# Attention elements multiplied in float32 instead of as rounded parts, in a three-part transformer kernel

### What is the reference?

```python
# x (8, 512, 64, 2) -> h (8, 512, 128): four small attentions (query width 8, value width 64) per batch
def _attn(q, k, v, scale):
    scores = jnp.einsum('bld,bmd->blm', q, k) / scale
    w = jax.nn.softmax(scores, axis=-1)
    return jnp.einsum('blm,bmd->bld', w, v)
ecg_out = inter_ecg + alpha * intra_ecg        # pcg_out likewise, with gamma
h = concatenate([ecg_out, pcg_out], axis=-1)
h = concatenate([cls_tok, h], axis=1)          # 513 rows
# eight heads, sigmoid instead of softmax; keys and queries 64 wide, values 16 wide
q = split(x @ Wq) * 64 ** -0.5; k = split(x @ Wk); v = split(x)
logits = jnp.einsum('bhid,bhjd->bhij', q + rel_content_bias, k)
out = jnp.einsum('bhij,bhjd->bhid', sigmoid(logits), v)
h = h + out                                    # x is layernorm(h)
# mixture of 8 experts, 128 -> 512 -> 128, top 2 of a softmax router
h = h + moe(layernorm(h))
```

### Which lines change?

Nothing is split into rounded and remaining parts after exp and tanh any more. ScalarE makes each element once, in float32: exp tiles into a ring xe of four, and tanh tiles two heads at a time, from two PSUM banks T in one instruction of 1,024 columns, into a ring te of eight. Values are plain float32: for tokens one matmul per tile (step av), for heads four matmuls of 32 output columns each, which write the four 32-partition bands of one PSUM bank (step use). The heads' logits come from queries and keys made ahead (steps qp and kp, two heads in the two 64-row halves), three fp32r products over 64 rows per head. The bank M is gone; its steps use the ring W. The weave has other lengths and offsets, and the order of tokens' steps places each av one or two tiles behind its exp.

```diff
-            def use(s):
-                ...
-                h, l_ = eh[:, es, :], el[:, es, :]
-                if kind == "exp":
-                    ...
-                    ins = three(Y[0:C + 1, :], (v1h[:, g, 0:C + 1], v1l[:, g, 0:C + 1]), (h, l_), t == 0, t == LT - 1)
-                else:
-                    ...
-                    values = vz[:, n % 2, t, head, :]
-                    mm(AC[:, head // 4, :], values, h, start=first, stop=False)
-                    ins = mm(AC[:, head // 4, :], values, l_, start=False, stop=last)
-                elif kind == "g":
-                    three(M[:], (mh[:, i, :], ml[:, i, :]), xa, True, True).then_inc(m_ready, 1)
+                elif kind == "qp":
+                    three(w, (wqh[:, tile(i)], wql[:, tile(i)]), xa, True, True).then_inc(w_ready, 1)
+                elif kind == "kp":
+                    three(w, (wkh[:, tile(i)], wkl[:, tile(i)]), xa, True, True).then_inc(w_ready, 1)
                 elif kind == "tanh":
-                    h, t = divmod(i, LT)
-                    wait(pe, g_ready, n * H + h + 1)
-                    three(w, (xa[0][:, tile(t)], xa[1][:, tile(t)]), (gh[:, h % 2, :], gl[:, h % 2, :]), True, True
-                          ).then_inc(w_ready, 1)
+                    pair, j, t = n * LT * PAIRS + i, i // 8 * 2 + i % 2, i % 8 // 2
+                    wait_read(pe, ("qp", j, n))
+                    wait_read(pe, ("kp", j, n))
+                    wait(pe, te_ready, pair)
+                    for part, (kp, qp) in enumerate(((kh, qh), (kh, ql), (kl, qh))):
+                        for r in range(2):
+                            head = slice(r * DK, (r + 1) * DK)
+                            ins = mm(T[:, r, :], kp[head, j, tile(t)], qp[head, j, :], start=part == 0, stop=part == 2)
+                    ins.then_inc(logits_in, 1)
+                elif kind == "use":
+                    ...
+                    wait(pe, te_ready, 2 * group + 2)
+                    ...
+                    for j in range(H // HALVES):
+                        band = slice(j * ROWS, (j + 1) * ROWS)
+                        ins = mm(AC[band, :], vz[:, n % 2, t, H // HALVES * k + j, :], te[:, (4 * group + j) % TRING, :],
+                                 start=t == 0, stop=t == LT - 1)
+                    ins.then_inc(te_used, 1)
+                elif kind == "av":
+                    ...
+                    mm(Y[0:C + 1, :], v1[:, t * ATT + at, 0:C + 1], xe[:, (n * LT * ATT + i) % XRING, :],
+                       start=t == 0, stop=t == LT - 1).then_inc(xe_used, 1)
 ...
-                a.activation(e[:, es, :], W[:, k, :], fn, scale=scale)
-                a.activation(eh[:, es, :], W[:, k, :], fn, scale=scale).then_inc(w_read[k], 1)
+                elif kind == "exp":
+                    ...
+                    a.activation(xe[:, at % XRING, :], W[:, slot(s), :], ACT.Exp, scale=float(DQ) ** -0.5
+                                 ).then_inc(w_read[slot(s)], 1)
+                elif kind == "tanh":
+                    ...
+                    a.activation(te[:, at:at + 2, :], T[:], ACT.Tanh, scale=0.5 * float(DK) ** -0.5).then_inc(te_ready, 1)
 ...
-                v.tensor_tensor(el[:, es, :], e[:, es, :], eh[:, es, :], ALU.subtract).then_inc(parts_ready, 1)
 ...
+                elif kind == "qp":
+                    wait(dve, qk_hi, n * 2 * PAIRS + 2 * i + 1)
+                    v.scalar_tensor_tensor(ql[:, i, :], W[:, slot(s), :], bias2[:, i:i + 1], qh[:, i, :].bitcast(F32),
+                                           ALU.add, ALU.subtract).then_inc(w_read[slot(s)], 1)
```

More of the change, by code:

```diff
@@ L97, in constants @@
     return c
[L100 to L104, removed]
+RING, XRING, TRING = 4, 4, 8
+HALVES, PAIRS = 2, H // 2
+W_SLOTS = {"k": 1, "q": 1, "v": 1, "max": 1, "shift": 1, "norm": 1, "exp": 1, "xT": 1, "tk": 1, "tq": 1, "qp": 1, "kp": 1,
+           "mix": 1, "yT": 1, "logits": 1, "rank": 1, "ft": 1, "fu": 2, "fy": 1}
 def parse(text):
@@ L113, in parse @@
     return steps
+EXPS = """
+    exp0 exp1 exp2 av0 exp3 av1 exp4 av2 exp5 av3 exp6 ot0 av4 exp7 av5 exp8 av6 exp9 av7 exp10 ot1 av8 exp11 av9 exp12 av10
+    exp13 av11 exp14 ot2 av12 exp15 av13 av14 av15 ot3 norm0 norm1 norm2 norm3 ln1 xT xp
+"""
 FIRST_HALF = parse("""
     k q v0 setup0 v1 max0 max1 max2 max3 max4 max5 max6 max7 setup1 max8 max9 max10 max11 max12 max13 max14
-    max15 setup2 neg shift qshift exp0 exp1 exp2 exp3 setup3 exp4 exp5 exp6 exp7 setup4 exp8 exp9 exp10 exp11
-    setup5 exp12 exp13 exp14 exp15 norm0 norm1 norm2 norm3 ln1 xT xp
-""")
+    max15 setup2 neg shift setup3 qshift setup4 setup5
+""" + EXPS)
 TOKENS = parse("""
     k q v0 v1 max0 max1 max2 max3 max4 max5 max6 max7 max8 max9 max10 max11 max12 max13 max14 max15 neg shift qshift
-    exp0 exp1 exp2 exp3 exp4 exp5 exp6 exp7 exp8 exp9 exp10 exp11 exp12 exp13 exp14 exp15
-    norm0 norm1 norm2 norm3 ln1 xT xp
-""")
[L126 to L130, removed]
+""" + EXPS)
+HEADS = parse("""
+    tk tq qp0 kp0 qp1 kp1 tanh0 tanh1 qp2 tanh2 av0 tanh3 kp2 tanh4 av1 tanh5 qp3 tanh6 av2 tanh7 kp3 tanh8 av3 at0 tanh9
+    tanh10 av4 tanh11 tanh12 av5 tanh13 tanh14 av6 tanh15 av7 at1
+""")
+HEADS = [("use" if k == "av" else k, i) for k, i in HEADS]
 ROUTE = parse("mix mid lnb yT logits topa topb topc topd rank pos")
@@ L133 @@
 CLASS = parse("cls0 clp0 cls1 cls2 clp2 cls3 clp3 cls4 cls5 clp5 cls6")
[L134 to L138, removed]
+LENGTH = {"k": 2.5, "q": 2.0, "v": 1.5, "max": 0.8, "neg": 2.5, "shift": 3.5, "qshift": 3.0, "exp": 0.9, "av": 0.9,
+          "ot": 0.0, "norm": 2.0, "ln1": 5.0, "xT": 3.0, "xp": 3.0, "tk": 0.7, "tq": 1.0, "qp": 1.0, "kp": 1.0, "tanh": 2.2,
+          "use": 1.1, "at": 1.0, "mix": 3.5, "mid": 5.0, "lnb": 4.0, "yT": 3.0, "logits": 4.0, "topa": 2.5, "topb": 2.5,
+          "topc": 2.5, "topd": 3.0, "rank": 2.0, "pos": 1.5, "scha": 1.5, "schb": 1.5, "schc": 1.5, "schd": 1.5, "cls": 3.0,
+          "clp": 1.0, "setup": 1.0, "ft": 1.0, "fu": 2.5, "fy": 2.5}
+LONG = {("v", 1): 3.0, ("max", 15): 2.5, ("av", 15): 3.0, ("use", 7): 1.5, ("kp", 1): 2.5}
 def experts(first, end):
@@ L164, in plan @@
 def plan():
-    steps = [(k, i, 0) for k, i in FIRST_HALF]
+    streams = [([(k, i) for k, i in FIRST_HALF], 0, -0.6, 0.0)]
     for b in range(B):
-        streams = [(HEADS, b, 0.0, 1.0)]
-        if b > 0:
-            streams.append((ROUTE + SCHED * (b > 1), b - 1, 0.085, 0.62))
+        streams.append((HEADS, b, b + 0.0, b + 1.03))
         if b + 1 < B:
-            streams.append((TOKENS, b + 1, 0.0, 0.97))
+            streams.append((TOKENS, b + 1, b + 0.03, b + 1.0))
+            streams.append((ROUTE + SCHED * (b > 0), b, b + 1.06, b + 1.7))
         if 3 <= b:
[L174 to L180, removed]
+            streams.append((experts(STAGES[b - 3], STAGES[b - 2]), B, b + 0.05, b + 1.0))
+    streams.append((CLASS, B, B - 0.4, B - 0.05))
+    streams.append((ROUTE + SCHED, B - 1, B + 0.05, B + 0.5))
+    streams.append((experts(STAGES[B - 3], STAGES[B - 2]), B, B + 0.0, B + 0.5))
+    streams.append((experts(STAGES[B - 2], NT), B, B + 0.5, B + 1.5))
+    return with_loads(weave(*streams)) + [("sum", b, B) for b in range(B + 1)]
 def with_loads(steps):
@@ L200, in with_loads @@
     return out
[L203 to L232, removed]
 PLAN = plan()
 def places():
-    w, e, m, nw, ne, nm = {}, {}, {}, 0, 0, 0
+    w, nw = {}, 0
     for s in PLAN:
-        w[s], e[s], m[s] = nw, ne, nm
+        w[s] = nw
         nw += W_SLOTS.get(s[0], 0)
[L244 to L249, removed]
+    return w
+W_AT = places()
 def slot(s, j=0):
     return (W_AT[s] + j) % RING
-def eslot(s):
-    return E_AT[s] % RING
 def tile(t):
@@ L277, in build @@
         ag = sb("ag", [P, 2])
-        biasT = sb("biasT", [DK, H])
+        biasT = sb("biasT", [P, H])
         clsr = sb("clsr", [B, D])
-        clsx = sb("clsx", [B, D])
         hc = sb("hc", [B, D])
-        mh, ml = sb("mh", [P, H, P], F32R), sb("ml", [P, H, P], F32R)
+        clsx = hc
+        wqh, wql = sb("wqh", [P, H * DK], F32R), sb("wql", [P, H * DK], F32R)
+        wkh, wkl = sb("wkh", [P, H * DK], F32R), sb("wkl", [P, H * DK], F32R)
+        bias2 = sb("bias2", [P, H // 2])
         u = sb("u", [P, H])
@@ L300, in build @@
         x = sb("x", [P, LT, D])
[L301 to L305, removed]
+        xT, yT = sb("xT", [P, L]), sb("yT", [P, L])
+        xh, xl = sb("xh", [P, L], F32R), sb("xl", [P, L], F32R)
+        vz = sb("vz", [P, 2, LT, H, ROWS])
+        qk = sb("qk", [P, 4, PAIRS, L], F32R)
         tk, tq = sb("tk", [P, 2, L]), sb("tq", [P, L])
@@ L354, in build @@
         w_read = [sem(f"w_read{i}") for i in range(RING)]
[L355 to L356 removed]
+        logits_in, te_ready, te_used, at_read = sem("logits_in"), sem("te_ready"), sem("te_used"), sem("at_read")
+        xe_used = sem("xe_used")
         e_read = sem("e_read")
[L358 removed]
         k_ready, kz_ready = sem("k_ready"), sem("kz_ready")
[L360 removed]
```

(114 more changed lines are left out.)

222 lines of the change are left out of this document (86 added, 136 removed).

### What does the profiler show before the change?

One profiled execution on the slowest core, in us unless ns is written; L12 is line 12 of the kernel. 1 busy time (PEld: TensorE's weight loads), 2 busy tenths in 40 slices (PEclk: granted clock), 3 DMA queues, 4 the chain that ended last, 5 costly groups with the idle time before them and its releaser, 6 DMA issues.

```text
span 1110.7 us, 13606 instructions
## 1 busy us (share of the span) xinstructions
PE 853.1 (77%) x3950; PEld 643.3 (58%) x3950; DVE 688.3 (62%) x1712; ACT 573.6 (52%) x1115; POOL 297.7 (27%) x492
## 2 busy tenths in 40 slices
PE   6857878897787788787897789876988988284870
PEld 3635655665565566566565566655666777174760
DVE  5458667877777677767677766676774675221224
ACT  0435964785377448654774458543864664031220
POOL 5031023035003502340136003421223153422230
PEclk8679999999999989998999889899999999598895
DMA  8000000000001000300021002100020031345337
GB/s 234 18 1 9 1 1 10 1 20 1 10 2 45 10 1 13 96 10 1 26 65 54 10 27 65 53 0 27 15 78 27 27 92 58 113 129 166 111 100 228
DMA packets 39145, 54.27 MB, mean 49 GB/s; under 512 B 6244, under 2 KB 28430, under 8 KB 39072
## 3 DMA queue, kind: packets, MB, share of 16 engines
q1 hardware_dynamic: 30160, 42.81, 13.2%
q0 software_dynamic: 4672, 8.49, 2.3%
q10 hardware_dynamic: 4240, 2.10, 0.6%
HBM read 41.60 MB, written 17.55 MB: 53 GB/s over the span
## 4 chain that ended last, share of the span: by engine, by line
PE 37%; DVE 19%; issue 18%; ACT 12%; DMA 6%; POOL 6%; SPq 2%; POOLq 0%; DVEq 0%; ACTq 0%
ACT eh L612 5%; PE W L1248 4%; PE W L1240 4%; DVE el L888 4%; PE W L1111 3%; ACT e L610 3%; POOL Xs L551 3%; PE W L1112 3%; PE W L1113 3%; DVE nm L920 3%; DMA fw<-fwd 2%; PE AC L1133 2%; PE AC L1134 2%; DMA Z<-ys,fr 1%; POOL Z L595 1%
## 5 line engine op out<-in xcount | busy, mean ns | idle before, releaser
L888 DVE TENSOR_TENSOR el<-e,eh 128x512 fp32r<-128x512 f32 x384 | 262.2, 694 | 185.2 <-ACT eh L612 172.3
L610 ACT ACTIVATE e<-W 128x512 f32<-128x512 f32 x384 | 234.9, 612 | 174.0 <-PE W L1113 155.5
L612 ACT ACTIVATE eh<-W 128x512 fp32r<-128x512 f32 x384 | 233.7, 608 | 16.3 <-PE Y L1113 10.2
L595 POOL DMA_INDIRECT Z<-ys,fr x80 | 81.7, 1021 | 235.6 <-DVE ys L1043 221.0
L1111 PE MATMUL W<-gh,xh 128*128 128x512 f32 x256 | 116.9, 457 | 29.5 <-DVE qs L932 11.9
L677 ACT ACTIVATE hs<-W,fw 128x256 f32<-128x256 f32 x160 | 65.8, 471 | 126.8 <-PE W L1240 126.8
L551 POOL DMA_INDIRECT Xs<-rows,posu x64 | 67.1, 1049 | 202.3 <-DVE posu L752 185.0
L1240 PE MATMUL W<-fx,fw 128*128 128x256 f32 x320 | 84.4, 411 | 31.4 <-DMA fw<-fwd 28.8
L1133 PE MATMUL AC<-eh,vz 128*128 128x512 f32 x256 | 107.0, 418 | 0.0
L1112 PE MATMUL W<-gl,xh 128*128 128x512 f32 x256 | 106.3, 415 | 0.0
L1113 PE MATMUL W<-gh,xl 128*128 128x512 f32 x256 | 105.5, 412 | 0.0
(11 more groups left out here) (233 smaller groups left out, 1462.0 us busy)
## 6 DMA issues: line engine op xcount, KB each, us to landing
fw<-fwd SPq DMA_DIRECT2D x40, 578.0 KB, 3.9
fr<-Xs SPq DMA_DIRECT2D x40, 130.0 KB, 2.6
fwd<-in_w SPq DMA_DIRECT2D x2, 2048.0 KB, 14.7
vz<-Z SPq DMA_DIRECT2D x8, 512.0 KB, 9.6
xin<-in_xT SPq DMA_DIRECT2D x8, 256.0 KB, 2.6
out<-e ACTq DMA_DIRECT2D x8, 256.0 KB, 5.3
Z<-ys,fr POOLq DMA_INDIRECT x80, 2.7
Xs<-blank SPq DMA_DIRECT2D x9, 130.0 KB, 3.4
```

The costliest lines, as they stand in the source:

```text
L610: a.activation(e[:, es, :], W[:, k, :], fn, scale=scale)
L612: a.activation(eh[:, es, :], W[:, k, :], fn, scale=scale).then_inc(w_read[k], 1)
L888: v.tensor_tensor(el[:, es, :], e[:, es, :], eh[:, es, :], ALU.subtract).then_inc(parts_ready, 1)
```

### What were the times without the change?

| what | before |
|---|---|
| time, median of three | 1109.98 us |
| profiled execution: time, span | 1112.5 us, 1110.7 us |
| PE busy (matmuls, latency included) | 853.1 us (77%) x3950 |
| DVE (VectorE) busy | 688.3 us (62%) x1712 |
| ACT (ScalarE) busy | 573.6 us (52%) x1115 |
| POOL (GpSimd) busy | 297.7 us (27%) x492 |
| mean granted TensorE clock | 0.912 |
| largest shares of the chain that ended last | PE 37%, DVE 19%, issue 18%, ACT 12% |

### What did the forecast say?

TensorE was to become the limit of the batch stages: 60 us ahead + 632 in the stages + 185 behind, less some slack in the float32 matmul estimate, about 850 us; 8 times in 10 between 755 and 970.

### What happened to the run time?

Change in run time: -15.2%.

The changed kernel takes 942.74 us in the median where the kernel before took 1109.8 us in the same comparison; the ratio is 0.8476, with a 95% interval of 0.8425 to 0.8527. That is 167 us less.

A forecast was written before the change was run, and what follows sets the result against it.

The forecast's parts named there:

- the column groups run side by side: Head value matmuls in the batch stages: four column groups at once, 8.5 us per batch instead of 34 one after another.
- The way to the other side that was named: Batch stages: column groups run in sequence or the granted clock falls; TensorE needs 100 to 120 us per batch, about 1125 us.
- the logits would cost half if the 64-row halves overlap: Heads' logits in the batch stages: 23 us per batch, or half of it if the two 64-row halves overlap.
- TensorE becomes the limit of the stages: Batch stages: with ScalarE and VectorE near 40 to 50 us per batch, TensorE limits at about 68 early, 90 late.
- the granted clock might fall: TensorE in the batch stages: thinner use lowers its clock; the other branch of the way to about 1125 us.
- the trip of an element through three engines set the pace before: Kernel before, eight batch stages: no engine full, the element's round trip sets about 98 us per early batch, 118 later.
- a stage was put at TensorE's work alone: Eight batch stages: about 68 us of TensorE per early batch and 90 per late one, 632 us in all.
- slack of the float32 price: End of the sum: some slack taken off because the 1.06 us estimate per 512-column float32 matmul holds it; about 850 us.
- the stretch ahead: Time before the eight batch stages, put at about 60 us.
- the 185 us behind: Time after the batch stages, the tail of experts with DMA share 0.50, expected to stay at 185 us.

### Why was the prediction in its range, and where it was off?

The kernel took 942.74 us; 850 were forecast, between 755 and 970, and faster with a chance of 0.88. The main cause of the gain is a pair of things that paid only together. ScalarE's second pass over every element and VectorE's subtraction are gone, and the float32 value matmuls that this calls for (the elements times the values) run side by side in four column groups, four heads in 32 output columns each. With the values made one head after another in full width the kernel took 1075.54 us, only 32 us below the 1107.88 us of the kernel before; with the two passes put back and all matmuls left as they are it took 1177.27 us, above it. Two parts of the change have no run of their own, the new order of the steps and the tanh of two heads in one instruction; their share of the gain is open.

- **That the column groups run side by side** was right, and it carried the forecast. Four float32 value matmuls of 32 columns take 0.99 us; 8.5 us per batch were forecast and 8 x 0.99 = 7.9 us measured. Of the 167 us gained, 133 hang on it (such losses overlap and don't add up to the gain). The way to the other side that was named, one group after another, was priced at about 1125 us and took 1075.54 us when it was made so. The Trainium skill, in "TensorE: Matmul & The Clock Gate", section "Part 3: Packing small matmuls", gives 2.38 times for three column groups of 512 columns; this trace agrees in kind, for four groups in float32: 3.43 us in full width (median, start to start) against 1.00 us, 3.4 times.
- **That the logits would cost half if the 64-row halves overlap** (two heads at once, each on 64 of the 128 rows) was right in kind and too good in size. A pair of heads takes 0.90 us in place of 1.39, not 0.70. With logits over all 128 rows the kernel took 978.01 us, so the halves bring 35 us. The missing 0.2 us stand at the two ends of each of the 128 pairs, where 64-row matmuls and others meet. The Trainium skill, in "TensorEngine Tiling (Array Packing)", section "Tiling Modes", says that a change of tiling mode drains the engine; the 0.2 us agree with it, and no run here separates a drain from another cost of the change.
- **That TensorE becomes the limit of the stages** was right. In the four runs that changed matmuls alone, the span followed PE's busy time: +134.5 us for +149.4 (values in full width), +36.8 for +42.8 (logits over 128 rows), +117.3 for +132.4 (both heads from one half), -67.8 for -70.8 (token values rounded). That the granted clock might fall did not happen here: its mean was 0.912 before and 0.908 after.
- **That the trip of an element through three engines set the pace before** is not borne out as it stands. 101.1 us of the gain in span are less busy time of TensorE and 70.4 us are less waiting. With the two passes put back into the changed kernel but no matmul waiting for them it took 1202.91 us, and with the value matmuls waiting for them 1177.27 us; TensorE's wait for the copy of the token sums alone grew from 26.5 to 71.6 us in the former. So there it is the passes in the engines' order of work, not the hops, that hold TensorE up. How much of the old 1110 us this was can't be taken from those runs, since the order of steps in the changed kernel leaves an element one or two tiles of time, the old one four, and the passes put back had two tiles in flight.
- **The step that failed in size: a stage was put at TensorE's work alone, 68 us per early batch and 90 per late one, 632 us in all, with nothing for its waits.** The eight stages, from 85.3 us to the last batch's sums at 754.3 us, took 669 us. The windows (length, then PE busy; the columns after are PEld, DVE, ACT, POOL, clock, DMA share and GB/s) are the first stage, the other three early ones, and the four late ones:

```profile
85.30:161.30 76.00, 65.94 (x305) 31.15 (x305) 31.15 (x77) 39.12 (x57) 5.89 (x7) 0.98 0.01 4
161.30:409.90 248.60, 218.80 (x1037) 109.95 (x1036) 119.10 (x386) 113.82 (x169) 48.92 (x57) 0.94 0.08 23
409.90:754.30 344.40, 303.13 (x1660) 179.92 (x1660) 161.84 (x552) 160.89 (x257) 89.56 (x104) 0.98 0.16 48
```

An early stage is 71 us of busy TensorE and 10 of waits, a late one 76 and 10. So TensorE's work was not underrated: it came to 588 us, where the sum had 632 and took 27 off at its end as slack of the float32 price, which makes 605. The 81 us of waits are what the sum lacked. Beside them the stretch ahead was put at 60 us and is 85 us (82 before), and the 185 us behind were right: 81 - 17 + 25 = 89 of the 93 us by which 850 was too low, and the rest is what the median time has over the profiled span. It was partly luck that the miss stayed inside the range, since late stages priced at 90 us and measured at 76 us of work hid a part of the waits.

A wait can cost more than its length. In the timeline of the kernel after, TensorE waits 1.65 us until ScalarE has copied the token sums out of Y, the only PSUM bank for them (start and length in us; the bracket is the idle time ahead):

```profile
278.11 0.58 ACT L564 COPY ot<-Y 65x512 f32<-65x512 f32 x1
278.74 0.19 PEld L1136 LDWEIGHTS Y<-xe,v 128*65 128x65 f32 x2 [1.95 <-ACT ot L564]
278.74 1.81 PE L1136 MATMUL Y<-xe,v 128*65 128x512 f32 x2 [1.65 <-ACT ot L564]
```

and the windows around it (granted clock is the third column from the end) are

```profile
274.00:277.00 3.00, 3.00 (x18) 1.05 (x10) 0.00 (x0) 0.88 (x2) 0.00 (x0) 1.00 0.00 0
277.00:280.00 3.00, 1.35 (x4) 0.53 (x3) 0.00 (x0) 1.69 (x3) 0.00 (x0) 0.82 0.00 0
280.00:283.00 3.00, 3.00 (x11) 1.93 (x9) 0.25 (x2) 0.60 (x1) 0.00 (x0) 0.50 0.00 0
283.00:286.00 3.00, 3.00 (x8) 1.58 (x6) 0.08 (x1) 0.77 (x2) 0.00 (x0) 0.54 0.00 0
286.00:289.00 3.00, 3.00 (x16) 1.13 (x18) 2.69 (x13) 1.79 (x3) 0.94 (x1) 1.00 0.00 0
```

Before the wait the clock stood at its upper level, 2.4 GHz; behind it TensorE worked for some 6 us at the lower, 1.2 GHz. Two records of a value matmul that take 1.02 us elsewhere take 1.81 and 1.95 us there. Over the whole kernel these waits stand first (view of the waits, kernel after):

```profile
PE Y L1136 <- ACT ot L564: 26.5, 20, 1.6
PE W L1174 <- DMA fw<-fwd: 24.8, 11, 9.2
PE W L1166 <- DMA fr<-Xs: 20.6, 2, 18.6
PE W L1098 <- DVE x L650: 13.7, 4, 8.3
PE T L1117 <- ACT te L559: 13.4, 15, 1.2
PE W L1093 <- ACT ot L564: 12.5, 8, 1.7
```

### What carries over to other kernels?

A float32 matmul of few output columns need not be dearer than two rounded ones of full width: four heads side by side, 0.99 us, cost less than eight rounded matmuls at 0.24 us each (1.92 us), and the work of splitting on two other engines falls away. Price both sides before choosing: without the groups the float32 matmuls ate all but 32 us of the gain. When an engine becomes the limit, its stage is its work plus its waits (588 and 81 us here), so put a term for waits into the sum, and try the cheapest proof that it is the limit: make its work smaller and see whether the span follows.

### What did the runs show of the hardware that was not expected?

- The same 3830 matmuls were busy for 752.0 us in one kernel and 858.7 us in another, where the mean granted clock was 0.816 in place of 0.908 and TensorE's time without work had grown from 187.2 to 320.6 us. With the busy time under the lower clock counted at half, 104 and 334 us of it, both come to about the same, 700 and 692 us. In the stretch shown above the low clock stands right behind a wait; there an engine that delays TensorE is charged twice.
- Six logits matmuls took 1.59 us in one 64-row half and 1.39 us over all 128 rows, though the number of columns is the same, and the kernels differ by 80 us (1058.31 and 978.01 us) at mean granted clocks of 0.867 and 0.922. The 0.2 us per pair make 26 us of that. The rest fits the clock: TensorE is busy under the lower clock for 214 us in the first trace and for 86 us in the second, which at half speed is an estimated 64 us, and 26 + 64 = 90 is the difference in PE busy (884.4 and 794.8 us). But no run changed the clock alone, and the first of the two kernels was run once.
